# Two graph layers: 136 products of the second pass in split form, gate weights loaded by rows, the last layer norm on VectorE

## The edit

Units of the second pass with an odd column above 8 are split too: the first two units of columns 9, 11 and 13, and all four of column 15, which is 136 units in all. Their high parts are made nine units ahead and their low parts eight. Since the split x2 of the upper columns is now read in the second pass, two of the nine places for groups are gone there. The first pass makes z_hi and z_lo for the last block row too. Gate weights are loaded in 128-byte rows and turned by VectorE in one instruction; each group's half is issued ahead of its x. The last layer norm runs on VectorE alone, with bn_stats and bn_aggr, and with an inverse root from an integer start and three Newton steps; its store goes out on two queues.

```diff
+NSECOND = 7
+ALONE_AHEAD = 4
...
+def split_second(c, t):
+    return c > NB // 2 and c % 2 == 1 and (t < 2 or c == NB - 1)
...
-        self.split = self.both
+        self.split = self.both or (group.second and split_second(c, t))
...
+    hi_at, lo_at = {}, {}
+    for u in split:
+        hi_ahead, lo_ahead = HI_AHEAD, LO_AHEAD
+        if units[u].group.second:
+            hi_ahead, lo_ahead = HI_AHEAD + ALONE_AHEAD, LO_AHEAD + ALONE_AHEAD
+        hi_at.setdefault(u - hi_ahead, []).append(units[u])
+        lo_at.setdefault(u - lo_ahead, []).append(units[u])
...
-    in_order = [3, 4, 5] + [(n_first + k) % NBUF for k in range(NBUF)] + [6, 7, 8]
+    in_order = [3, 4, 5] + [(n_first + k) % NBUF for k in range(NBUF)] + [6]
...
-            k = in_order[(g.n - n_first) % NALL]
+            k = in_order[(g.n - n_first) % NSECOND]
...
-    w_rows = w.rearrange("(S q b t i) -> S q i b t", q=4, b=4, t=UT, i=Q)
+    w_rows = w.rearrange("(S q b t i) -> S q (b t) i", q=4, b=4, t=UT, i=Q)
...
+                load_half(sp, g, 0)
                 if g.n < NB // 2:
                     load_x(sp, g, 0)
-                load_half(sp, g, 0)
...
-            sp.wait_ge(last_y, 1)
-            for q in range(4):
-                sp.dma_start(out_rows[r // 4, r % 4, q], y[q * Q:(q + 1) * Q]).then_inc(last_stored, 16)
+            store_last(sp, 0)
...
-                if u + HI_AHEAD in split_at:
-                    high(units[u + HI_AHEAD])
+                for unit in hi_at.get(u, []):
+                    high(unit)
...
+            store_last(act, 1)
...
-                if u + LO_AHEAD in split_at:
-                    low(units[u + LO_AHEAD])
+                for unit in lo_at.get(u, []):
+                    low(unit)
+                if u == 30:
+                    dve.wait_ge(w_loaded, 16 * NB)
+                    nc.vector.transpose(w_in.rearrange("p c t -> p (c t)"), w_turn[:, :]
+                                        ).then_inc(w_turned, 1)
...
-            dve.wait_ge(pool_through, 1)
-            dve.wait_ge(act_done, NJ)
-            add_relu1(nc.vector, step, jobs[-1][1])
...
-            norm(nc.vector, step, y[:, :, :], root_by_pool).then_inc(last_y, 1)
+            dve.wait_ge(last_whole, 1)
+            dve.wait_ge(act_done, NJ)
+            step(nc.vector.scalar_tensor_tensor(v[:, :, :], act_out[:, :, :], OUT_EPS,
+                                                x_full[:, jobs[-1][1]], ALU.add, ALU.add))
+            steps_done()
+            for t in range(UT):
+                step(nc.vector.bn_stats(stats[:, t, :], v[:, t, :]))
+            steps_done()
+            for t in range(UT):
+                step(nc.vector.bn_aggr(moments[:, t, :], stats[:, t, :]))
...
+            for _ in range(3):
+                steps_done()
+                step(nc.vector.tensor_tensor(rest, root, root, ALU.mult))
+                steps_done()
+                step(nc.vector.tensor_tensor(rest, rest, half_var, ALU.mult))
+                steps_done()
+                step(nc.vector.scalar_tensor_tensor(root, rest, 1.5, root, ALU.add, ALU.mult))
+            steps_done()
+            nc.vector.tensor_tensor(last_out[:, :, :], v[:, :, :], wide(root), ALU.mult
+                                    ).then_inc(last_y, 1)
...
-                    pool.dma_start(w_in[q * Q:(q + 1) * Q, 4 * S:4 * S + 4], w_rows[S, q],
-                                   allow_slow_non_contiguous=True).then_inc(w_loaded, 16)
+                    at, half = q * Q + S % 2 * (Q // 2), S // 2 * Q
+                    pool.dma_start(w_turn[at:at + Q // 2, half:half + Q], w_rows[S, q]
+                                   ).then_inc(w_loaded, 16)
...
-                if r < NB - 1:
-                    step(g.tensor_tensor(z_hi[:, r], y[:, :, :], wide_zero, ALU.add))
-                    step(g.tensor_tensor(z_lo[:, r], y[:, :, :], z_hi[:, r].bitcast(F32), ALU.subtract))
-                else:
+                step(g.tensor_tensor(z_hi[:, r], y[:, :, :], wide_zero, ALU.add))
+                step(g.tensor_tensor(z_lo[:, r], y[:, :, :], z_hi[:, r].bitcast(F32), ALU.subtract))
+                if r == NB - 1:
                     step(g.tensor_copy(x_full[:, r], y[:, :, :]))
```

More of the change, by code:

```diff
@@ L7 @@
 F32R = mybir.dt.float32r
+I32 = mybir.dt.int32
 AX = mybir.AxisListType
@@ L34 @@
 OUT_EPS = 1e-4
+ROOT_START = 1597463007.0
 class Group:
@@ L195, in build @@
         w1_row = sb("w1_row", [P, D])
+        w_turn = sb("w_turn", [P, NB * UT])
         w_in = sb("w_in", [P, NB, UT])
@@ L210, in build @@
         var = sb("var", [P, UT])
+        stats = sb("stats", [P, UT, 6])
+        moments = sb("moments", [P, UT, 2])
+        last_rstd = sb("last_rstd", [P, 3, UT])
         rstd = sb("rstd", [P, UT])
@@ L222, in build @@
         w_loaded = sem("w_loaded")
+        w_turned = sem("w_turned")
         weights_loaded = sem("weights_loaded")
@@ L240, in build @@
         pool_step = sem("pool_step")
-        pool_through = sem("pool_through")
         dve_step = sem("dve_step")
-        last_var = sem("last_var")
-        last_rstd = sem("last_rstd")
+        last_whole = sem("last_whole")
         last_y = sem("last_y")
@@ L286, in row_sum @@
         def row_sum(g, step, dst, src):
-            if g is nc.vector:
-                return step(g.tensor_reduce(dst, src[:, :, :], AX.X, ALU.add))
             half = D // 2
@@ L340, in load_x, with store_last @@
                                     ).then_inc(x_loaded[c], 16)
+        last_out = agg.rearrange("p k (t d) -> p k t d", t=UT)[:, NJ % 2]
+        def store_last(queue, half):
+            r = jobs[-1][1]
+            queue.wait_ge(last_y, 1)
+            for q in (2 * half, 2 * half + 1):
+                queue.dma_start(out_rows[r // 4, r % 4, q], last_out[q * Q:(q + 1) * Q]
+                                ).then_inc(last_stored, 16)
         block = ctx.enter_context(nc.Block())
@@ L346, in _ @@
             for g in groups:
+                load_half(sp, g, 0)
                 if g.n < NB // 2:
                     load_x(sp, g, 0)
-                load_half(sp, g, 0)
-            r = jobs[-1][1]
-            sp.wait_ge(last_y, 1)
-            for q in range(4):
-                sp.dma_start(out_rows[r // 4, r % 4, q], y[q * Q:(q + 1) * Q]).then_inc(last_stored, 16)
+            store_last(sp, 0)
             sp.wait_ge(last_stored, 64)
@@ L462, in _ @@
             for g in groups[:len(upper)]:
+                load_half(act, g, 1)
                 load_x(act, g, 1)
-                load_half(act, g, 1)
             act.dma_start(w0[:, :], w_agg).then_inc(weights_loaded, 16)
@@ L468, in _ @@
                           ).then_inc(weights_loaded, 16)
-            for u in range(-HI_AHEAD, NU + TAIL):
+            for u in range(NU + TAIL):
                 for g in loads_at.get(u, []):
+                    load_half(act, g, 1)
                     if g.n < NB // 2:
                         load_x(act, g, 1)
-                    load_half(act, g, 1)
                 if u == 40:
-                    act.wait_ge(w_loaded, 16 * NB)
+                    act.wait_ge(w_turned, 1)
                     nc.scalar.activation(exp_w[:, :, :], w_in[:, :, :], ACT.Exp, scale=-1.0
                                          ).then_inc(exp_done, 1)
-                if u + HI_AHEAD in split_at:
-                    high(units[u + HI_AHEAD])
+                for unit in hi_at.get(u, []):
+                    high(unit)
                 if u - SUM_AT in job_ending:
@@ L550, in step, with steps_done @@
                 ins.then_inc(dve_step, 1)
+            def steps_done():
                 dve.wait_ge(dve_step, count[0])
-            dve.wait_ge(pool_through, 1)
+            dve.wait_ge(last_whole, 1)
             dve.wait_ge(act_done, NJ)
-            add_relu1(nc.vector, step, jobs[-1][1])
-            def root_by_pool(step):
-                dve.sem_inc(last_var, 1)
-                dve.wait_ge(last_rstd, 1)
-            norm(nc.vector, step, y[:, :, :], root_by_pool).then_inc(last_y, 1)
+            step(nc.vector.scalar_tensor_tensor(v[:, :, :], act_out[:, :, :], OUT_EPS,
[7 more added lines that the diff above has]
+            steps_done()
+            step(nc.vector.tensor_tensor(v[:, :, :], v[:, :, :], wide(moments[:, :, 0]), ALU.subtract))
+            root, half_var, rest = last_rstd[:, 0], last_rstd[:, 1], last_rstd[:, 2]
+            step(nc.vector.tensor_scalar(half_var, moments[:, :, 1], LN_EPS, None, ALU.add))
+            steps_done()
+            step(nc.vector.tensor_scalar(rest.bitcast(I32), half_var.bitcast(I32), 1, None,
+                                         ALU.logical_shift_right))
+            steps_done()
+            step(nc.vector.tensor_scalar(root.bitcast(I32), rest.bitcast(I32), -1.0, ROOT_START,
+                                         ALU.mult, ALU.add))
+            step(nc.vector.tensor_scalar(half_var, half_var, -0.5, None, ALU.mult))
+            for _ in range(3):
+                steps_done()
```

(14 more changed lines are left out.)

## The computation

```python
agg = relu((adj @ x) @ W_agg)                       # first layer
s = sigmoid(w)[:, None]
x = layernorm(x + s * agg + (1.0 - s) * x)          # eps 1e-5
support = x @ weight                                # second layer
adj_norm = adj / sum(adj, axis=1)
x = layernorm(x + relu(adj_norm @ support) + 1e-4)
```

## The kernel as it stood

| what | value |
| --- | --- |
| time, median of 3 runs | 1698.11 us (1697.98 to 1698.39) |
| the profiled execution: time, span | 1699.11 us, 1697.3 us |
| TensorE matmul busy | 1644.8 us, 97% |
| VectorE busy | 1237.4 us, 73% |
| ScalarE busy | 301.9 us, 18% |
| GpSimd busy | 575.6 us, 34% |
| DMA | 428.84 MB, mean 253 GB/s |
| chain that ended last | TensorE 89% of the span, its queue on ScalarE 5% |

### One profiled run, no edit

One profiled execution on the slowest core, in us unless ns is written; L12 is line 12 of the kernel. 1 busy time (PEld: TensorE's weight loads), 2 busy tenths in 40 slices (PEclk: granted clock), 3 DMA queues, 4 the chain that ended last, 5 costly groups with the idle time before them and its releaser, 6 DMA issues.

```text
span 1697.3 us, 17205 instructions
## 1 busy us (share of the span) xinstructions
PE 1644.8 (97%) x5312; PEld 984.3 (58%) x5312; DVE 1237.4 (73%) x1085; ACT 301.9 (18%) x401; POOL 575.6 (34%) x922
## 2 busy tenths in 40 slices
PE   5889999999999999999999999999999999999996
PEld 2335545655666676677767787887544444444442
DVE  4587669676779678787878888889867856675761
ACT  0000001111221232232323333343000000000000
POOL 2031341241340403223140414137215545654363
PEclk9989999999999999999999999999999999999998
DMA  9999999999998937887877768669999999999950
GB/s 271 332 338 301 298 274 266 273 249 261 247 241 226 244 98 211 220 222 205 210 219 213 210 179 224 183 184 236 337 337 348 332 349 339 309 342 311 294 161 12
DMA packets 475947, 428.84 MB, mean 253 GB/s; under 512 B 54288, under 2 KB 472976, under 8 KB 475856
## 3 DMA queue, kind: packets, MB, share of 16 engines
q1 hardware_dynamic: 235584, 207.98, 44.7%
q10 hardware_dynamic: 235440, 207.92, 43.8%
q0 software_dynamic: 4832, 11.84, 2.2%
HBM read 419.40 MB, written 8.13 MB: 252 GB/s over the span
## 4 chain that ended last, share of the span: by engine, by line
PE 89%; ACTq 5%; DVE 2%; DMA 1%; issue 1%; POOL 1%; ACT 1%; POOLq 0%
PE sums L359 87%; ACTq L333 4%; PE fin L413 2%; DVE a_lo L496 1%; ACTq L339 1%; DMA in_z_hi<-adj 1%; DMA a_full<-adj 1%; ACT a_hi L430 0%; DVE a_full L491 0%; DVE in_x_hi L491 0%; POOL sq L293 0%; ACT part L444 0%; DMA y_out<-y 0%; POOL y_out L643 0%; ACT agg L440 0%
## 5 line engine op out<-in xcount | busy, mean ns | idle before, releaser
L491 DVE STREAM_TRANSPOSE a_full<-a_full 128x1024 f32<-128x1024 f32 (+1 forms) x464 | 556.1, 1221 | 104.7 <-DMA a_full<-adj 104.5
L359 PE MATMUL sums<-a_full,x_full 128*128 128x512 f32 x1024 | 449.5, 596 | 26.4 <-DVE a_full L491 26.4
L359 PEld LDWEIGHTS sums<-a_full,x_full 128*128 128x128 f32 x1024 | 195.3, 191 | 265.8 <-issue 257.3
L496 DVE TENSOR_TENSOR a_lo<-a_full,a_hi 128x1024 fp32r<-128x1024 f32 x206 | 274.1, 1331 | 102.3 <-ACT a_hi L430 102.1
L430 ACT ACTIVATE a_hi<-a_full 128x1024 fp32r<-128x1024 f32 x206 | 214.1, 1058 | 465.3 <-PE sums L359 319.2
L599 POOL DMA_DIRECT2D partial<-part x15 | 9.9, 658 | 602.7 <-ACT part L444 602.7
L359 PE MATMUL sums<-a_hi,x_lo 128*128 128x512 f32 x480 | 200.0, 417 | 0.0
L359 PE MATMUL sums<-a_hi,x_hi 128*128 128x512 f32 x480 | 190.2, 396 | 0.0
L359 PE MATMUL sums<-a_hi,z_hi 128*128 128x512 f32 x480 | 188.9, 394 | 0.0
L359 PE MATMUL sums<-a_hi,z_lo 128*128 128x512 f32 x480 | 187.4, 390 | 0.0
L359 PE MATMUL sums<-in_z_lo,x_full 128*128 128x512 f32 x400 | 176.8, 592 | 0.9 <-DVE in_z_lo L491 0.9
(11 more groups left out here) (85 smaller groups left out, 1282.0 us busy)
## 6 DMA issues: line engine op xcount, KB each, us to landing
a_full<-adj SPq DMA_DIRECT2D x920, 128.0 KB, 5.5
a_full<-adj ACTq DMA_DIRECT2D x920, 128.0 KB, 6.3
in_z_hi<-adj SPq DMA_DIRECT2D x216, 128.0 KB, 7.0
in_z_hi<-adj ACTq DMA_DIRECT2D x216, 128.0 KB, 7.8
in_z_lo<-adj SPq DMA_DIRECT2D x216, 128.0 KB, 7.1
in_z_lo<-adj ACTq DMA_DIRECT2D x216, 128.0 KB, 7.7
in_x_hi<-adj SPq DMA_DIRECT2D x184, 128.0 KB, 7.5
in_x_hi<-adj ACTq DMA_DIRECT2D x184, 128.0 KB, 8.1
```

Source lines behind the costliest of these rows:

```text
L359: return nc.tensor.matmul(dst, left, right, start=start, stop=False, skip_group_check=True)
L491: nc.vector.transpose(chunk, chunk).then_inc(turned, 1)
L496: nc.vector.tensor_tensor(pair_of(room(unit.group, low=True), unit), pair_of(room(unit.group), unit), high_of(pair).bitcast(F32), ALU.subtract
```

## A guess before measuring

The prediction took TensorE to bound the second pass and transfers the start. It summed 26 (split) + 3 (start) + 2 (end) = 31, less 1 for new waits: 1698 to 1668 us, range 1661 to 1679.

## Measured

Change in run time: -1.2%.

The changed kernel takes 1677.95 us in the median of four runs (1674.4 to 1680.45), the kernel before 1698.05 us beside it (1697.61 to 1698.39). The ratio is 0.988, with a 95% interval of 0.9862 to 0.9898: 20.1 us faster. The trace at hand is of the shortest of the four, 1674.4 us with a span of 1672.6 us; a second trace, of 1677.18 us, stands under the experiments.

The account below looks back on a forecast made before the run.

Parts of the forecast that it names:

- I take 0.22 us for a one-pass product: Second pass, TensorE: assumed price of one one-pass product; a split unit needs three, 0.66 us instead of 0.85.
- the count: Stretch 1050:1100 before the change, mostly split units: 216 TensorE records, 0.23 us each, some long f32 ones thought among them.
- 26: Second pass, TensorE: 0.19 us saved for each of 136 split units, about 26 us, all on the path.
- 0.85 us for an unsplit unit: Second pass, stretch 1250:1300: TensorE busy throughout with 130 records, two per unsplit f32 product, so about 0.85 us a unit.
- Less 1 for new waits: Whole kernel: 1 us taken off the summed gain of 31 us for new waits.
- The fear behind it: Second pass: VectorE, in order at over 90%, or transfers with seven buffers come too late, so TensorE waits.
- 40.7 of 50 us: VectorE before the change: busy time in what the forecast took as its fullest 50 us stretch.
- 91%: Second pass: VectorE's forecast busy share with the added low parts and a shorter pass, up from about 68%.
- About 2 us: End of kernel: no trip to GpSimd, fused statistics and two store queues should return about 2 us.
- off the path: Second pass: the split's price, 68 more high parts on ScalarE and 68 more low parts on VectorE (90 us), delays nothing.
- About 3 us: Transfer-bound start: loading gate weights by rows, and the matrix ahead of x, should return about 3 us.
- The slower side: Second pass: TensorE waits for turns at every second group, about 1 us each, ending at 1705 us; slower given 0.04.

## Afterwards

### Why the prediction came out as it did

The forecast was 1668 us, within 1661 to 1679; measured were 1677.95 against 1698.05 us, 1 us inside that range. The direction and the bounding engine were right; the gain was 20 us instead of 30.

The main cause of the gain is as forecast: in the second pass TensorE is the limit, and 136 units take three one-pass products instead of one in full float32. Between the two dense products (a block row's finished sums times the weights) that bound that pass TensorE took 472.8 us before and 453.7 and 454.5 us in two traces after, 19.1 and 18.3 us less. With all of the change but the split that time was 472.83 us as before; with 72 units split it was 462.8 us. In whole times, the split alone gave 14.0 us and all the rest alone 7.2 us, which nearly add up to the 20.1 us.

The step that failed first is "I take 0.22 us for a one-pass product". It was taken below the 0.231 us of the count because long float32 records were thought to be among the 216. There are none: that stretch of the kernel before (1050 to 1100 us) holds six forms of one-pass product, 36 records each (busy us, mean ns | idle before).

```profile
L359 PE MATMUL sums<-a_lo,z_hi 128*128 128x512 f32 x36 | 14.4, 400 | 0.0
...
L359 PE MATMUL sums<-a_hi,z_lo 128*128 128x512 f32 x36 | 14.0, 389 | 0.0
```

So the count was right as it stood. From start to start a one-pass product takes 0.2325 us, in the trace of before as after, so a unit takes 0.70 us against 0.859 us, and 136 units are worth 21.9 us, not 26. The other price, 0.85 us for an unsplit unit, was right but does not follow from the 130 records as they were told: two records a unit give 0.77 us. Sixteen of the 130 are short records of two dense products, and without them it comes out. The Trainium skill, "TensorE: Matmul & The Clock Gate", section "Wait — 56ns, not 53.3ns?", gives 215.7 ns from start to start for a warm matmul of 512 columns; the one-pass products do not agree with it, at 232.5 ns with the granted clock at full, and the measurement decides. A quarter of the full float32 product's 0.859 us is 215 ns, but that it is made in four such steps no run here shows.

"Less 1 for new waits" was too little: 2.8 and 3.6 us of the 21.9 are lost in the two traces, part of it at the head of the pass, where ScalarE's first high part stands behind its queue's load issues. The fear behind it was unfounded. (The 40.7 of 50 us that the forecast calls VectorE's fullest is so for the second pass; the first pass's row before shows 43.6.) In the trace nearest the median VectorE came to 86% (380.5 of 440 us between 1210 and 1650 us) where 91% was forecast, and in the fullest of its 50 us stretches (1510 to 1560 us) it was busy for 49.2 us while TensorE ran without a wait; transfers ran at 314 GB/s, and seven places for groups instead of nine cost nothing.

"About 2 us" at the end was 1.1 to 1.3 us, and for a reason the forecast did not see. By itself, without the split, the new last norm and store shorten the time from the last dense product to the end from 16.5 to 11.5 us, 5 us, of which only 1.0 us lies in the norm and most of the rest in SyncE's last wait (0.2 instead of 3.6 us). The split by itself lengthens it to 21.3 us. With both it is 15.3 to 15.5 us. So the net gain near the forecast is luck: a gain forecast 3 us too small, less a cost of some 4 us that was put at nothing. The forecast called the split's price on VectorE "off the path"; in the last block rows it is not. VectorE's low parts delay the reciprocal that GpSimd's norm of the row before the last needs (3.8 instead of 1.1 us after the dense product starts) and stretch GpSimd's additions (2.13 and 1.07 us instead of 1.26 and 0.21 us), and the end then follows GpSimd's last store by 10.5 us. That GpSimd's store sets it was shown by freeing VectorE from GpSimd: VectorE's stores were issued 8.6 instead of 10.8 us after the last dense product starts, and the end came no closer (15.7 us). Making the high and low parts four units earlier, which let GpSimd finish 2.8 us earlier, brought it to 12.7 us, as this has it. With the split alone, where VectorE has to wait until that store has landed, it starts 1.5 us after the last issue; what fills the other 9 us is not shown.

"About 3 us" at the start can't be told apart from the spread. The first product starts at 13.0 instead of 19.0 us, but the stage is bound by transfers until about 110 us and TensorE waits longer later in it. Six traces with the new start reach the first pass's last dense product at 1203.6 to 1207.1 us, two with the old one at 1205.7 and 1208.0 us: 1.6 us apart in the mean.

In the trace whose time is nearest the median the sum is 2.5 us at the start, 18.3 us in the pass and 1.1 us at the end, 21.9 us of span. So of the ten missing microseconds some four are the one-pass product's price, some three the waits, and the rest the start, the end and what lies between a trace and the medians.

The slower side, TensorE waiting about 1 us at every second group, did not come: five waits of 0.3 to 0.6 us are all in the trace nearest the median.

### What to carry to other kernels

Price a matmul by the distance of starts in an undisturbed row of the trace, not by the mean of its records. Before dividing a stretch by the number of its records, look at which records it holds. When one engine gets work that is "off the path", look at the last stage separately: there its backlog can be on the path (some 4 us here), and a gain of like size can hide it. Before freeing the engine that the last wait names, look for what else ends then; here that wait was only the visible one of two.

### What was not expected of the hardware

A one-pass product of 512 columns stepped 232.5 ns at the full granted clock, where a quarter of a full float32 product is 215 ns; why three of them cost more than three quarters was not tested. The end of the span followed GpSimd's last store issue by 10.5 to 10.6 us in four traces: two of the changed kernel, one with the last norm freed of GpSimd, one with the longer lead. Low parts on VectorE and additions on GpSimd stretched each other, from 1.18 to 1.72 us and from 1.26 to 2.13 us.
